# Four chained attention blocks on eight cores: engine orders and PSUM units written out as tables

## What was changed

The cost model, the scheduler and the filler pass leave the kernel, and five texts take their place: for each engine the list of its jobs in order. On TensorE a word also names the PSUM unit (`@R1`) and the fillers ahead of the job (`+14:A`, 14 of them written to unit A). The table loads of ScalarE, which before hung on the last turn or hid job before another function's use, are jobs of their own (`table.gelu.0`); there are six, as in the kernel before. What the jobs do is not changed.

```diff
@@ -159,523 +159,173 @@
-SLACK = 0.13
-MODE_SWITCH = 0.095
-TABLE_LOAD = 1.28
...
-WAKE = 0.085
-FILLER = 0.107
...
-AHEAD = {
-    ("PV", 0): -828, ("PV", 1): 21, ("PV", 11): 0.25, ("PV", 12): 101.25, ("PV", 13): 2.5, ("PV", 14): 374,
...
-def plan():
...
-        first = min(options, key=lambda o: o[0])
-        start, e, j, i, unit = max((o for o in options if o[1] == first[1] and o[0] <= first[0] + SLACK),
-                                   key=lambda o: rank[(o[2], o[3])] - 4 * (o[0] - first[0])
-                                   - STAY * (o[1] == "PE" and small_tiles(o[2]) != tiled)
...
+PE_ORDER = """
+col@R0+9:A ctxT@R2+10:A turn.0.0@R1+2:A turn.0.1@R0+2:A kc.0@R2+2:A k.0.0@R0+4:A q.0.0@ACC+7:A sel.kc.0.0@R1+14:A
+sel.k.0.0.0@R2+6:A sel.k.0.0.1@R0 sel.q.0.0.0@R1 v.0.0@R2 sel.q.0.0.3@R0 S.0.0.1.both@R1 sel.q.0.0.1@R2
+S.0.2.1.both@R0 sel.q.0.0.2@R1 S.0.0.0.both@R2 S.0.1.1.both@R0 S.0.3.1.both@R1 S.0.3.0.both@R2 S.0.1.0.both@R0
+S.0.2.0.both@R1+1:A vc.0@R0 turn.0.3@R2 sel.kc.0.1@R1 nm.0@R2 sel.kc.0.3@R0+2:A turn.0.2@R2 ST.0.0@B
+S.1.0.0.both@R1 S.1.1.1.both@R2 ST.0.1@A q.0.1@R0 S.1.3.1.both@R1 ST.0.A@B S.1.2.1.both@R2 PV.0.0@ACC
+S.1.2.0.both@R0 S.1.1.0.both@R1 PV.0.1 S.1.0.1.both@R2 k.0.1@R0 S.1.3.0.both@R1 ST.0.B@B sel.kc.0.2@R2
+sel.k.0.0.2@R1 v.0.1@R0 PV.0.A nm.1@R2 sel.k.0.0.3@R0 S.2.3.1.both@R1 S.2.2.1.both@R2 ST.1.0@A S.2.0.0.both@R1
+ST.1.1@B S.2.1.1.both@R2 PV.0.B S.2.1.0.both@R0 S.2.0.1.both@R1 S.2.2.0.both@R2 PV.1.0@ACC kc.1@R0
+S.2.3.0.both@R2 ST.1.A@A S.3.1.1.both@R1 S.3.3.1.both@R2 S.3.1.0.both@R0 PV.1.1 ST.1.B@B nm.2@R1 PV.1.A
+S.3.2.1.both@R0 S.3.0.0.both@R2 S.3.3.0.both@R1 ST.2.0@A S.3.0.1.both@R2 ST.2.1@B out.0@R0 PV.1.B
...
+S.7.2.0.self@R0 ST.6.0@B PV.5.B ST.6.1@A S.7.1.0.self@R2 S.7.3.1.self@R1 ST.6.2@B turn.2.0@R0 PV.6.0@ACC
+ST.6.3@A turn.2.1@R1 S.7.3.0.ctx@R2 S.7.0.0.self@R0 PV.6.1 ST.6.A@A S.7.3.0.self@R1 hid.0@R2 hid.1@R1 PV.6.2
+nm.7@R0 PV.6.3 ST.6.B@A PV.6.A ST.7.0@B ffn.0.0@R0 ffn.0.1@R2 ST.7.1@A out.5@R1 PV.6.B ST.7.2@B turn.3.0@R2
+turn.3.1@R0 ST.7.3@A PV.7.0@ACC k.1.0@R0 q.1.0@R1 PV.7.1 ST.7.A@A PV.7.2 vc.1@R0 PV.7.3 ST.7.B@B PV.7.A PV.7.B
+out.6@R1 out.7@R0 sel.q.1.0.2@R2 sel.q.1.0.0@R1 sel.q.1.0.3@R0 v.1.0@R1 sel.q.1.0.1@R2 sel.k.1.0.0@R0
+turn.2.2@R2 sel.k.1.0.1@R1 hid.2@R2 S.8.0.0.half@R0 turn.2.3@R2 ffn.0.2@R0 S.8.1.0.half@R2 S.8.2.0.half@R1
+hid.3@R0 S.8.3.0.half@R1 S.9.0.0.half@R2 ffn.0.3@R0 S.9.2.0.half@R1 nm.8@R2 S.9.3.0.half@R0 S.9.1.0.half@R1
+sel.k.1.0.2@R2 turn.3.2@R0 ST.8.0@A ST.8.1@B sel.k.1.0.3@R1 nm.9@R0 PV.8.0@ACC turn.3.3@R2 PV.8.1
+S.10.0.0.half@R0 S.10.1.0.half@R2 k.1.1@R1 ST.9.0@B out.8@R0 ST.9.1@A S.10.3.0.half@R2 S.10.2.0.half@R1 kx.c@R0
+PV.9.0@ACC S.11.0.0.half@R0 sel.k.1.1.0@R1 S.11.1.0.half@R2 S.11.2.0.half@R0 PV.9.1 nm.10@R2 S.11.3.0.half@R1
...
+PV.27.B out.26@R1 out.27@R0+1:R0 ffn.1.1@R2 turn.12.3@R0 turn.5.0@R1 turn.12.2@R2 wo.2.3@R0 wo.2.2@R1 turn.7.1@R2
+lin.0@R0 vd.1@R2 turn.5.3@R1 gate.0@A lin.3@R1 turn.5.2@R2 gate.3@B lin.2@R0 gate.2@A ffn.1.0@R2 kd.1@R1
+turn.7.0@R2 ffn.1.3@R0 own.0@R1 ffn.1.2@R2 turn.7.3@R1 kd.0@R0 turn.7.2@R2 qd.m.0@R1 kd.3@R0 vd.2@R2 kd.2@R1
+vd.0@R0 vd.3@R2 own.1@R1 qd.m.1@R0 Sd.m.0@R2 Sd.m.1@R0 pt.m.0@R2+5:A pt.m.1@R1+1:A pv.m.0@R2 pv.m.1@R1
+turn.8.0@R1+21:A turn.8.1@R1+4:A Sd.c.0@R0 Sd.c.1@R1 pt.c.0@R0+2:A pt.c.1@R2+1:A pv.c.0@R1 pv.c.1@R0 turn.9.0@R0+24:A
+h1.0@R1+3:A turn.9.1@R0+2:A h2.0@R2 h1.1@R1 h2.1@R0+4:A turn.10.0@R2+11:A turn.10.1@R0+3:A Sd.d.0@R1 Sd.d.1@R0+2:A
+pt.d.0@R2+3:A pt.d.1@R1+2:A pv.d.0@R0 pv.d.1@R2
+"""
+
...
+ACT_ORDER = """
...
+ST.3.0 ST.3.1 ST.3.A ST.3.B nm.4 acc.3 ST.4.0 ST.4.1 ST.4.2 ST.4.3 ST.4.A nm.5 ST.4.B ST.5.0 acc.4 ST.5.1 ST.5.2
+ST.5.3 ST.5.A nm.6 ST.5.B ST.6.0 acc.5 ST.6.1 turn.2.0 ST.6.2 ST.6.3 turn.2.1 ST.6.A table.gelu.0 hid.0 nm.7
+hid.1 table.exp.1 ST.6.B ST.7.0 ST.7.1 acc.6 turn.3.0 turn.3.1 ST.7.3 k.1.0 ST.7.2 q.1.0 ST.7.A ST.7.B acc.7
+sel.q.1.0.2 sel.q.1.0.0 sel.q.1.0.3 sel.q.1.0.1 turn.2.2 table.gelu.2 hid.2 turn.2.3 hid.3 nm.8 table.exp.3
+turn.3.2 ST.8.0 ST.8.1 nm.9 turn.3.3 acc.8 k.1.1 ST.9.0 kx.c ST.9.1 sel.k.1.1.0 nm.10 acc.9 q.1.1 sel.k.1.1.1
+ST.10.0 ST.10.1 sel.k.1.1.2 nm.11 nm.12 acc.10 ST.11.0 sel.k.1.1.3 ST.11.1 nm.13 acc.11 ST.12.2 ST.12.3 nm.14
+scale.12 ST.13.2 ST.13.3 scale.14 scale.13 acc.12 ST.14.2 nm.15 acc.13 ST.14.3 ST.15.2 acc.14 ST.15.3 scale.15
...
+Sd.m.0 Sd.m.1 pt.m.0 pt.m.1 turn.8.0 turn.8.1 Sd.c.0 Sd.c.1 pt.c.0 pt.c.1 table.gelu.4 turn.9.0 h1.0 turn.9.1
+h2.0 h1.1 h2.1 table.exp.5 turn.10.0 turn.10.1 Sd.d.0 Sd.d.1 pt.d.0 pt.d.1
...
+DVE_ORDER = """
...
+nm.7 ffn.0.0 mom.3.0 ffn.0.1 mom.3.1 out.5 hat.3.0 hat.3.1 k.1.0 mid.k.1.0 q.1.0 mid.q.1.0 vc.1 out.6 out.7
+att.2 mom.1.2 att.3 scl.1.2 mom.1.3 hat.1.2 mom.2.2 scl.1.3 v.1.0 hat.1.3 hat.2.2 mom.2.3 sel.k.1.0.0 hat.2.3
+S.8.0.0.half sel.k.1.0.1 ffn.0.2 mom.3.2 S.8.2.0.half S.8.1.0.half S.8.3.0.half S.9.0.0.half hat.3.2 ffn.0.3
...
+POOL_ORDER = """
+v_ones head_cols rstd.0.0 rstd.0.1 rstd.0.2 qzero.1 rstd.0.3 nm.0 nm.1 ones.k.0.1 nm.2 split nm.3 nm.4 nm.5
+vxzero rstd.1.1 nm.6 rstd.1.0 rstd.2.0 rstd.2.1 nm.7 bias.b2.0 bias.b2.1 rstd.3.0 rstd.3.1 rstd.1.2 rstd.1.3
...
+SP_ORDER = """
+later mid.q.0.1 mid.k.0.1 stk.q.0.1 stk.k.0.1 mid.kc.1 mid.q.1.1 stk.q.1.1 mid.q.2.0 stk.kc.1 stk.q.2.0 store.0
+store.1
+"""

+def program_order():
+
+    orders, bank_of, fillers = {}, {}, {}
+    for engine, text in (("PE", PE_ORDER), ("ACT", ACT_ORDER), ("DVE", DVE_ORDER), ("POOL", POOL_ORDER), ("SP", SP_ORDER)):
+        orders[engine] = []
+        for word in text.split():
+            word, _, extra = word.partition("+")
+            word, _, unit = word.partition("@")
+            job = tuple(int(part) if part.isdigit() else part for part in word.split("."))
+            orders[engine].append(job)
+            if unit:
+                bank_of[job] = unit
+            if extra:
+                n, _, where = extra.partition(":")
+                fillers[job] = (int(n), where)
+    return orders, bank_of, fillers
...
 def four_cross_attention_blocks(nc: bass.Bass, out: bass.AP, x_in, ctx_in, mask_in, rows_in, bc_in, weights_in):
-    ORDER, BANK_OF, _, _, FILLERS = plan()
+    ORDER, BANK_OF, FILLERS = program_order()
...
-        TABLES = {"ST": ACT.Exp, "scale": ACT.Exp, "hid": ACT.Gelu, "gate": ACT.Exp}
-
-        def table_to_fetch(job):
-
-
-            at = ORDER["ACT"].index(job)
-            users = [i for i, j in enumerate(ORDER["ACT"]) if j[0] in TABLES]
-            last, following = max(i for i in users if i <= at), next((i for i in users if i > at), None)
-            if following is None or any(j[0:2] == ("turn", 2) for j in ORDER["ACT"][last:at]):
-                return None
-            had, needs = (TABLES[ORDER["ACT"][i][0]] for i in (last, following))
-            return needs if needs != had else None
...
             r.then_inc(frees(job), 1)
-            if k == 2 and table_to_fetch(job) == ACT.Gelu:
-                act_fetch(act, ACT.Gelu)
...
                 act.activation(hidden(t), ps, ACT.Gelu).then_inc(frees(job), 1)
-                if table_to_fetch(job) == ACT.Exp:
-                    act_fetch(act, ACT.Exp)
...
-            elif what == "to_gelu":
-                act_fetch(act, ACT.Gelu)
-            elif what == "to_exp":
-                act_fetch(act, ACT.Exp)
+            elif what == "table":
+                act_fetch(act, ACT.Gelu if job[1] == "gelu" else ACT.Exp)
```

More of the change, by code:

```diff
@@ L542, in schedule @@
-def schedule(jobs):
-    followers = {j: [] for job in jobs for j in (job, ("begun", job))}
-    for j, (_, _, deps, _) in jobs.items():
-        for d in deps:
-            followers[d].append(j)
-    rank = {}
-    def way(j):
-        if (j, 0) not in rank:
-            _, stages, _, lag = jobs[j]
-            rest = lag + max((way(f) for f in followers[j]), default=0.0)
-            for i in reversed(range(len(stages))):
-                if i == 0:
-                    rest = max([rest] + [way(f) for f in followers[("begun", j)]])
-                rest += stages[i][1] + AFTER.get(stages[i][0], 0.0)
-                rank[(j, i)] = rest
-        return rank[(j, 0)]
-    for j in jobs:
-        way(j)
-    rank = {(j, i): r + AHEAD.get(group_of(j), 0.0) for (j, i), r in rank.items()}
-    clock = dict(BEGIN)
-    free = {u: 0.0 for u in ROTATING + PAIRED + ("ACC",)}
-    done, banks, starts, busy = {}, {}, {}, {e: 0.0 for e in ENGINES}
-    order = {e: [] for e in ENGINES}
-    for job in jobs:
-        if job[0] == "load":
-            clock[jobs[job][1][0][0]], busy[jobs[job][1][0][0]], order[jobs[job][1][0][0]] = 0.0, 0.0, []
-    waiting = {j: len(set(d)) for j, (_, _, d, _) in jobs.items()}
-    ready = {(j, 0): 0.0 for j in jobs if not waiting[j]}
-    tiled, table = False, "exp"
-    while ready:
-        options = []
-        for (j, i), at in ready.items():
-            bank, stages, _, _ = jobs[j]
-            e = stages[i][0]
-            start, unit = max(at, clock[e]), None
-            if e == "ACT" and TABLE_OF.get(j[0], table) != table:
```

(169 more changed lines are left out.)

303 lines of the change are left out of this document (16 added, 287 removed), and 36 rows, old and new, of the table AHEAD.

## What the kernel has to compute

```python
# x (4, 512, 128), ctx_1024 (4, 154, 128), float32
# block L0: causal self-attention joined with attention to the context, 16 heads of 8, then a gelu FFN
qkv = (_ln(x, g1, be1) @ w_qkv + b_qkv).reshape(b, t, 3, h, dh)
...
attn = jax.nn.softmax(jnp.where(mask, scores, -jnp.inf), axis=-1)
x = x + attn_out
hdn = jax.nn.gelu(_ln(_ln(x, g2, be2), gf, bf) @ w1 + b1, approximate=False)
x = x + (hdn @ w2 + b2)
# block L1: self-attention, then attention to the context (16 heads each), then a gated FFN
x = attention(ln32(x, ln1_s, ln1_b), ln32(x, ln1_s, ln1_b), Wq1, Wkv1, Wo1, bo1) + x
x = attention(ln32(x, ln2_s, ln2_b), context, Wq2, Wkv2, Wo2, bo2) + x
x = geglu_ff(ln32(x, ln3_s, ln3_b), Wff1, bff1, Wff2, bff2) + x
# block L2: one-head attention to itself, then to the context, two gelu layers, each with layer norms
x = layernorm(attention_block(x, x, ...) + res, g_d, b_d)
x = layernorm(attention_block(x, y, ...) + res, g_d, b_d)
x = jax.nn.gelu(x @ f0_w + f0_b, approximate=False)
x = jax.nn.gelu(x @ f1_w + f1_b, approximate=False)
x = layernorm(x + res, g_d, b_d)
# block L3: one-head attention to the context
return out + left
```

## The kernel as it stood

| | |
|---|---|
| median time of 3 runs | 260.13 us (260.04 to 260.6) |
| span of the profiled execution, slowest core | 258.1 us |
| spans of the 8 cores | 256.6 to 258.1 us, granted clock 1.000 on each |
| TensorE busy | 243.1 us (94%), 2367 matmuls |
| VectorE busy | 183.2 us (71%), 506 instructions |
| ScalarE busy | 161.6 us (63%), 297 instructions |
| GpSimd busy | 66.2 us (26%), 197 instructions |
| chain that ended last | PE 76%, DVE 14%, ACT 5%, issue 4%, POOL 1% |

### Profiler output for the unedited kernel

The page is one execution under the profiler, slowest core; times in us unless marked ns, Lnnn a source line. Parts: engine busy times, 40 slices in busy tenths (PEclk is TensorE's granted clock), DMA queues, the critical chain, the costliest instruction groups (busy, mean ns, idle before and its releaser), DMA issues.

```text
span 258.1 us, 6869 instructions; the slowest of 8 cores (256.6 to 258.1 us)
## 1 busy us (share of the span) xinstructions
PE 243.1 (94%) x2367; PEld 160.2 (62%) x2367; DVE 183.2 (71%) x506; ACT 161.6 (63%) x297; POOL 66.2 (26%) x197
## 2 busy tenths in 40 slices
PE   7998999999999897899999999999999999997976
PEld 4795776665657657665665454455466569866754
DVE  7659888889955449898888988947455456637562
ACT  2572685665767846577988767586776846351553
POOL 4148432212311304231332121113303212014230
PEclk9999999999999999999999999999999999999999
DMA  4693055100000000000210000310000000000000
GB/s 136 146 285 128 3 156 129 39 3 3 0 4 3 0 3 0 0 3 1 82 46 0 3 0 3 94 32 3 3 3 0 3 0 3 0 3 1 4 0 20
DMA packets 9767, 8.64 MB, mean 33 GB/s; under 512 B 2189, under 2 KB 9351, under 8 KB 9607
## 3 DMA queue, kind: packets, MB, share of 16 engines
q1 hardware_dynamic: 9111, 7.66, 10.9%
...
## 4 chain that ended last, share of the span: by engine, by line
PE 76%; DVE 14%; ACT 5%; issue 4%; POOL 1%; DVEq 0%; POOLq 0%
PE psum L1150 13%; PE psum L1119 11%; PE psum L1047 7%; PE psum L1082 6%; DVE mx L1649 5%; PE psum L1171 3%; PE psum L1146 3%; PE psum L999 3%; PE psum L1074 3%; PE psum L1188 3%; PE psum L1291 3%; PE psum L1098 3%; PE psum L1078 2%; PE psum L1251 2%; PE psum L1014 2%
## 5 line engine op out<-in xcount | busy, mean ns | idle before, releaser
L1649 DVE TENSOR_REDUCE mx<-psum 128x1 f32<-128x512 f32 (+5 forms) x176 | 94.8, 584 | 20.0 <-PE psum L1074 7.1
L1483 ACT ACTIVATE E<-psum 128x1024 f32<-128x1024 f32 (+1 forms) x72 | 68.6, 977 | 21.0 <-PE psum L1119 15.1
L1119 PE MATMUL psum<-q_stack,k_stack 100*128 100x256 bf16 (+1 forms) x224 | 34.5, 265 | 0.8 <-ACT q_stack L1471 0.7
L1150 PE MATMUL psum<-E,v_self 128*9 128x256 f32 (+1 forms) x448 | 32.9, 366 | 0.1
L1951 POOL TENSOR_TENSOR rs<-mv,nhalf 128x1 f32<-128x1 f32 x34 | 18.9, 558 | 40.8 <-DVE mv L1609 40.5
L1082 PE MATMUL psum<-k_stack,q_stack 100*128 100x512 bf16 (+3 forms) x96 | 28.4, 327 | 0.6
L1969 POOL TENSOR_SCALAR nm<-mx 128x8 bf16<-128x8 f32 x28 | 6.8, 244 | 78.0 <-DVE mx L1649 61.5
L1119 PEld LDWEIGHTS psum<-q_stack,k_stack 100*128 100x128 bf16 x224 | 20.9, 97 | 7.5 <-issue 1.7
L1471 ACT COPY q_stack<-psum 4x512 bf16<-4x512 bf16 x28 | 16.0, 571 | 13.0 <-PE psum L1098 12.7
L1251 PE MATMUL psum<-identb 128*128 128x256 bf16 x146 | 22.2, 294 | 0.0
L1251 PEld LDWEIGHTS psum<-identb 128*128 128x128 bf16 x146 | 15.3, 107 | 3.8 <-issue 0.8
...
## 6 DMA issues: line engine op xcount, KB each, us to landing
...
```

Of the source, the lines that this page charges most:

```text
L1119: mm = pe.matmul(ps[:, j * HT:j * HT + HT - q0], k, q, start=True, stop=not masked)
L1150: mm = pe.matmul(o, v, e[:, j, 0:HT - q0], start=first, stop=last, tile_position=(0, KB * j), skip_group_check=True)
L1483: r = act.activation(e[:, :, 0:m], ps.rearrange("p (j t) -> p j t", j=4)[:, :, 0:m], ACT.Exp)
L1649: dve.tensor_reduce(o, src, AX.X, ALU.max).then_inc(frees(job), 1)
```

## Forecast, written ahead of the run

The prediction took TensorE to bound the long middle, leaving at most 6.88 us of idle time to remove. It summed 260.13 - 2.2 (middle) - 0.3 (start), with 0 for the end, to 257.6 us, range 254.6 to 261.2 us.

## Measured

The kernel now needs 2.4% less time.

| | before | after |
|---|---|---|
| median time | 260.15 us (260.04 to 260.6) | 254.26 us (253.57 to 254.52) |
| ratio, 95% interval | | 0.9763 (0.9741 to 0.9785) |
| spans of the 8 cores | 256.6 to 258.1 us | 251.3 to 252.6 us |

What follows compares the result with a forecast made beforehand.

Steps and rivals of the forecast that it cites:

- busy time counted as fixed: Middle, 22 to 228 us: TensorE busy 199.12 of 206.00 us, so an order can remove at most 6.88 us idle.
- what shorter queueing between the matmuls gives: Between TensorE's matmuls in the long middle: a gain beyond the idle time, put at nothing.
- a third of the middle's idle time: TensorE idle from 22 to 228 us: a third of 6.88 us would go, put at 2.2 us.
- Two places: First pair's second table load (1.49 us of chain) and 92.00 to 98.40 us (1.71 us idle): neither goes away whole.
- the last 30 us: Last 30.10 us, 24.07 us of TensorE, many fillers: chains of normalizations that no order shortens, 0 us.
- the start: First 22 us, with 19.95 us busy and loads behind them: a gain of 0.3 us.
- The way to the other side: Three rotating units: seven stops of 0.29 us, 2.0 us lost against 0.6 us recovered, 261.5 us; chance of slower 0.20.

## Afterwards

### Why the prediction named the right side and missed the size

The prediction was 257.6 us, within 254.6 to 261.2 us, and the kernel took 254.26 us, 5.9 us less than before where 2.5 us were forecast.

**The main cause.** The new order of the jobs on TensorE makes the kernel faster, and the eviction orders and PSUM units keep what it gives. With evictions in TensorE's order and units strictly in turn, the new order took 261.44 us and the old one 266.96 us, 5.5 us apart; with each kernel's own eviction orders and units they are 254.26 and 260.15 us, 5.9 us apart. Planned evictions and units are worth 5 to 6 us, but to both kernels: without them the ratio to the kernel before went from 0.9763 to 1.0 (2.4%) in the new one and from 1 to 1.0198 (2.0%) in the old one. Units and evictions have to fit each other. With TensorE's new order kept, the kernel took 254.26 us with the evictions and units of its tables, 267.75 us with these evictions and units in turn, 262.76 us with these units and evictions in TensorE's order, and 261.44 us with both rules.

In the pair under the same rules the norms, GpSimd's jobs, the transfers and the table loads also had the places of their own table. With GpSimd's constants, SyncE's transfers and one table load put back to their old places, the mean span of the new kernel rose by 0.25 us only; the timed runs (254.66 to 257.91 us) scatter too much to confirm that. The places of the norms on VectorE go with TensorE's order and were not tried alone.

**What of the gain is idle and what is busy time.** Over the eight cores the mean span fell by 5.23 us: TensorE's idle time from 15.59 to 12.41 us (3.18 us) and its busy time from 241.67 to 239.62 us (2.05 us). In the middle alone, between the 24th and the 504th of TensorE's 564 jobs, idle time fell from 6.15 to 4.15 us (2.0 us) and busy time from 182.91 to 179.79 us (3.1 us); behind it busy time rose by 1.12 us and idle time fell by 0.68 us.

**Step that failed: busy time counted as fixed.** The prediction took TensorE's idle time in the middle, 6.88 us, as all that an order can remove, and put what shorter queueing between the matmuls gives at nothing, since the matmuls stay the same. This term measured 3.1 us in the middle, more than the idle time that was counted. An experiment shows that waits lie in busy time: with TensorE's order and units untouched and only the evictions reordered, its busy time rose from 239.62 to 241.69 us. The page counts a matmul as busy until its modelled end, so two things that depend on the order sit inside the busy time.

- A change between the small-tile jobs (PV, nm, vc, ST on the last 26 context rows) and the others costs about 0.10 us: of the 152 such boundaries in the kernel before, some 130 have the next matmul begin 0.08 to 0.12 us later than the columns of the last one account for (visible idle time taken off), while some 310 of about 435 boundaries without a change lie below 0.04 us. The new order has 146 changes instead of 152, which makes about 0.6 us, an estimate from these two counts. The Trainium skill says the same in kind: in "TensorEngine Tiling (Array Packing)", Key Properties, changing the tiling mode drains TensorE. The trace agrees, with about 0.10 us each time.
- A wait for an eviction that is shorter than the modelled tail of the matmul before it leaves no idle time. From 163 to 168 us of the kernel before TensorE is busy 5.00 of 5.00 us, yet the chain that ended last runs through VectorE's maxima for 4.20 us there. First the stretch, then the piece of the chain:

```profile
163.00:168.00 5.00, 5.00 (x49) 2.66 (x41) 4.94 (x11) 3.70 (x6) 0.00 (x0) 1.00 0.45 132
```

```profile
163.67 4.20 DVE mx L1649 x7
```

The kernel before shows this stretch of chain, and the prediction did not use it. For rounds 16 to 19 (last PV of round 15 to last PV of round 19), where this block lies, the new kernel needs 28.8 us instead of 32.4 us (means of the eight cores). At the boundaries without a change of tiles, the time beyond the columns and without visible idle time fell by 2 to 3 us over the kernel (from about 16 us, depending on how overlapping matmuls are counted); how much of that is short waits and how much is the overlap of neighbouring matmuls (a PV behind an nm, 17 times instead of 14, gains about 1 us in the same sum) was not told apart by a run. From one job to the next TensorE's time without visible idle time fell from 94.5 to 91.0 us; inside the jobs it rose from 147.0 to 148.4 us, which stays open, so that some 2.05 us are left.

**Idle time, about right.** The prediction took a third of the middle's idle time, 2.2 us (a third of 6.88 us is 2.3 us), and the traces show 2.0 us; over the whole kernel it is 3.18 us against 2.5 us. Two places were named and both were thought to give way in part. They gave way nearly whole, and other places took some back, so the size came out right partly by luck.

- At 98 us the first selection of the second block (job sel.q.1.0) waited 1.4 us for VectorE's casts. The prediction read that vc.1 (the context's values) still stands ahead of out.6 and out.7 (outputs of rounds 6 and 7) and concluded that the wait does not go away whole. It overlooked that k.1.0 and q.1.0 (keys and queries of the second block) with their casts now stand ahead of all three; in the new kernel TensorE idles 0.28 us from 92.00 to 98.40 us instead of 1.71 us. With these projections put back behind out.7 the wait of 1.5 us returned, and the mean span rose from 252.03 to 253.70 us (the timed runs, 256.19 to 258.73 us, scatter too much to give the size).
- At the table loads, 1.28 us each, the prediction priced the second one at 1.49 us of the chain and expected only a part of it to go, since an eviction of scores still stands ahead of the first load. The first pair is off the chain: TensorE was busy 6.00 of 6.00 us around them, where the kernel before had it busy 0.78 of 1.50 us. The third load, at 102.44 us on the chain before and not named, has left it too. Their share is read from the traces only; of the six loads an experiment moved one, by one job, along with other things.

**Where it is made.** The old orders up to the output of round 9 (122.8 us) with the new ones behind gave 256.97 us, the reverse 257.5 us: 3.3 and 2.8 us of gain, 6.1 us together. It is no single place.

**Right: the last 30 us; the start for 22 us only.** The last stretch was put at 0 us, because it hangs on chains of normalizations, and stayed as long (mean of the cores 30.23 and 30.29 us). The start was put at 0.3 us, and the lead when the scores of round 0 were done, at 21.4 us, was 0.5 us. It was lost again: when round 4 began, at 48 us, the new kernel was 0.6 us behind.

**The way to the other side** was a fixed order that claims a unit before its eviction ends, put at 2.0 us of loss. In the new kernel no such loss outweighed the gain; with its units replaced by a rotation the loss was 13.5 us, of which a lower TensorE clock is a part (last section).
